# Scores of all 16 heads per key block in four 32-row strips, with the sums folded on GpSimd

## The diff under test

A step is now a key block: 125 keys by all 16 heads, 1,792 columns in four PSUM banks, as four 32-row strips of two heads, once for each group. The score buffer is single; of the heads in a block, those in banks 0 and 1 go ScalarE's way (maxima of one bank at a time) and those in banks 2 and 3 the way of subtraction. For the sums of the latter GpSimd adds the two halves of the queries and VectorE reduces what is left. The value products of a block come two blocks later. Their operands and the query operand are laid out anew for strips of two heads. The projections move in TensorE's order: bank `J[0]` now serves the third value projection and the output projection, bank `J[1]` the turns and the query projection, bank `J[2]` the keys and the first two value projections. The residual of a batch comes two batches later and its turn three later. The router's logits are computed with the activations as weights, which needs no copies and turns.

```diff
-RING = 4
+PRING, VRING = 3, 2
-RT = 2
+RT = 4
-        S = [bank[0:KR, 2 * k:2 * k + 2, 0:4 * TQ] for k in range(2)]
+        S = bank[0:KR, 0:RT, 0:4 * TQ]
...
-            def scores(s, u):
-                g, kt, n = u // KT, u % KT, 6 * s.b + u
...
-                if KIND[u - 2] == "A":
-                    wait(pe, exp_done, n - 1)
-                else:
-                    wait(pe, sub_done, split(n - 1))
-                for r in range(RT):
-                    rows = slice(RW * r, RW * (r + 1))
-                    last = mm(S[u % 2][:, r, :], kT[s.par][rows, g, kt * KR:(kt + 1) * KR],
-                              qbd[s.par][rows, g, :, :], start=True, stop=True, tile_position=(RW * r, 0))
+            def scores(b, kt):
+                n = KT * b + kt
...
+                wait(pe, expa_done, n)
+                wait(pe, sub_done, n)
+                for g in range(G):
+                    for r in range(RT):
+                        rows = slice(RW * r, RW * (r + 1))
+                        last = mm(S[:, r, g * HR * TQ:(g + 1) * HR * TQ], kT[b % 2][rows, g, kt * KR:(kt + 1) * KR],
+                                  qbd[b % 2][rows, g, :, :], start=True, stop=True, tile_position=(RW * r, 0))
+                last.then_inc(qk_done, 1)
...
+            def project_o(b):
+                pe.wait_ge(oT_ready, b + 1)
+                pe.wait_ge(v_sb, min(2 * b + 4, 2 * B))
...
+                    last = mm(J[0][0:TQ, 0:E], oT[:, g, :], wo_s[:, g, :], start=(g == 0), stop=(g == G - 1))
...
+            def step(b):
...
+                if has(b):
+                    scores(b, 0)
+                if has(b - 1):
+                    values(b - 1, 1)
+                if has(b - 3):
+                    turn_xn2(b - 3)
+                if has(nxt):
+                    project_k(nxt, 0)
+                if has(b):
+                    wait(pe, x2_ready, b - 1)
+                    project_v(b, (2,), J[0])
...
+                if has(b):
+                    scores(b, 1)
+                if has(b - 1):
+                    values(b - 1, 2)
+                if has(nxt):
+                    project_k(nxt, 1)
+                    project_q(nxt)
...
+                if has(b):
+                    scores(b, 2)
+                    values(b, 0)
+                if has(nxt):
+                    pe.wait_ge(k_sb, G * nxt + G)
+                    project_v(nxt, (0, 1), J[2])
...
+                if has(b - 1):
+                    project_o(b - 1)
...
+                if has(b + 2):
+                    turn_x(b + 2)
...
+            def exps(b, kt):
+                n = KT * b + kt
+                wait(act, pv_done, n + 1 - PRING)
+                for h in range(HA):
+                    if h % 4 == 0:
+                        act.wait_ge(maxa_done, 2 * n + h // 4 + 1)
+                    last = nc.scalar.activation(prob[n % PRING][:, h, :], S[:, h // 4, (h % 4) * TQ:(h % 4 + 1) * TQ],
+                                                ACT.Exp, bias=mx[n % 2][:, h:h + 1], accum_out=zz[n % 2][:, h:h + 1])
+                last.then_inc(expa_done, 1)
+                act.wait_ge(sub_done, n + 1)
+                nc.scalar.activation(prob[n % PRING][:, HA:H, :], prob[n % PRING][:, HA:H, :], ACT.Exp).then_inc(expb_done, 1)
...
+            def maximum(b, kt):
...
+                for r in range(2):
+                    nc.vector.tensor_reduce(m[:, r, :], heads[:, r, :, :], AX.X, ALU.max, negate=True).then_inc(maxa_done, 1)
+                nc.vector.tensor_reduce(m[:, 2:4, :], heads[:, 2:4, :, :], AX.X, ALU.max).then_inc(maxb_done, 1)
+                dve.wait_ge(maxb_done, n + 1)
+                wait(dve, pv_done, n + 1 - PRING)
+                nc.vector.tensor_tensor(prob[n % PRING][:, HA:H, :].rearrange("k (r h) q -> k r h q", r=2), heads[:, 2:4, :, :],
+                                        m[:, 2:4, :].unsqueeze(3).to_broadcast([KR, 2, 4, TQ]), ALU.subtract).then_inc(sub_done, 1)
...
+            def one_over_sum(b, kt):
+                n = KT * b + kt
+                dve.wait_ge(half_done, n + 1)
+                nc.vector.tensor_reduce(zz[n % 2][:, HA:H], half, AX.X, ALU.add).then_inc(sum_done, 1)
...
+                nc.vector.reciprocal(rz[n % 2], zz[n % 2]).then_inc(rz_ready, 1)
...
+            def step(b):
...
+                if has(b):
+                    maximum(b, 0)
+                if has(b - 1):
+                    one_over_sum(b - 1, 2)
+                if has(b - 2):
+                    residual(b - 2)
+                if has(b):
+                    maximum(b, 1)
+                    one_over_sum(b, 0)
+                if has(b - 1):
+                    pick_heads(b - 1)
...
+                if has(b):
+                    maximum(b, 2)
+                    one_over_sum(b, 1)
+                    add_bv(b, (2,), J[0])
+                if has(b + 1):
+                    add_bv(b + 1, (0, 1), J[2])
...
+            def fold_sums(b, kt):
+                n = KT * b + kt
+                pool.wait_ge(expb_done, n + 1)
+                wait(pool, sum_done, n)
+                nc.gpsimd.tensor_tensor(half, prob[n % PRING][:, HA:H, 0:TQ // 2], prob[n % PRING][:, HA:H, TQ // 2:TQ], ALU.add
+                                        ).then_inc(half_done, 1)
```

More of the change, by code:

```diff
@@ L32 @@
 KT, KR = 3, 125
-UNITS = G * KT
-KIND = "ABABAB"
+PAIRS = B * KT
+HA = 8
 NE, FF = 8, 1024
@@ L128, in build @@
         qbd = [late.take(P, G, HR, TQ) for _ in range(2)]
-        prob = [late.take(KR, HG, TQ) for _ in range(RING)]
+        prob = [late.take(KR, H, TQ) for _ in range(PRING)]
+        half = late.take(KR, HB, TQ // 2)
+        vs = [late.take(KR, H, D) for _ in range(VRING)]
         qs = [late.take(P, G, TQ) for _ in range(2)]
@@ L139, in build @@
         xnT = early.take(P, EC, TQ)
-        vs = [early.take(KR, P) for _ in range(RING)]
         bvb = early.take(KR, E)
@@ L143, in build @@
         b2b = early.take(TQ, E)
-        mx = [early.take(KR, HG) for _ in range(2)]
-        zz = [early.take(KR, HG) for _ in range(2)]
-        rz = [early.take(KR, HG) for _ in range(2)]
+        mx = [early.take(KR, H) for _ in range(2)]
+        zz = [early.take(KR, H) for _ in range(2)]
+        rz = [early.take(KR, H) for _ in range(2)]
         st1, mv1 = early.take(TQ, B, 6), early.take(TQ, B, 2)
@@ L200, in build @@
         XTp, Yp = bank[:, 6, :], [bank[:, 7, :], bank[:, 5, :]]
-        in_ctx, in_xn = late.whole[:, ctx_at:ctx_at + 2 * EC * TK], work[:, 0:2 * E]
-        LOGITS = [(4 * k, 4, in_ctx[0:NE, 4 * k * TQ:4 * (k + 1) * TQ], J[1 - k % 2]) for k in range(3)]
-        LOGITS += [(B - 4, 3, in_xn[0:NE, 0:3 * TQ], bank[:, 0, :]), (B - 1, 1, in_xn[0:NE, 3 * TQ:4 * TQ], bank[:, 1, :])]
+        LG = J[2][0:TQ, 0:B * NE]
         cst_in, gates_in, small_in = sem("cst_in"), sem("gates_in"), sem("small_in")
@@ L237, in build, with has, phase1 @@
         comb1, comb2, out_stored = sem("comb1"), sem("comb2"), sem("out_stored")
[L239 to L260, removed]
+        def has(b, lo=0, hi=B - 1):
+            return lo <= b <= hi
+        def phase1(step):
+            for b in range(-1, B + 3):
+                step(b)
         def tiles_loop(engine, tile_step):
@@ L310, in load_for_later @@
                                  zeros.unsqueeze(1).to_broadcast([P, TILES, E])).then_inc(slots_zeroed, 16)
-            def step(s):
-                b = s.b
-                if s.has(0, B - 3):
+            def step(b):
+                if has(b, 0, B - 3):
                     sp.wait_ge(v_ps, 2 * b + 2)
-                    sp.dma_start(ctx_s[s.par], ctxT[b + 2]).then_inc(ctx_in[s.par], 16)
-                if s.has(-1, B - 2):
+                    sp.dma_start(ctx_s[b % 2], ctxT[b + 2]).then_inc(ctx_in[b % 2], 16)
+                if has(b, -1, B - 2):
                     sp.dma_start(pieces[:, b + 1, :], w2[b + 1]).then_inc(w_in, 16)
@@ L320, in step @@
                     load_for_later(b)
-                if s.has(2, B + 1):
+                if has(b - 2):
                     sp.wait_ge(xn2_ready, b - 1)
-                    sp.dma_start(xn2_d[b - 2], xn2[s.par]).then_inc(xn2_stored[s.par], 16)
-            phase1(sp, step)
+                    sp.dma_start(xn2_d[b - 2], xn2[b % 2]).then_inc(xn2_stored[b % 2], 16)
+            phase1(step)
             def stage_rows(b):
@@ L408, in values @@
[L408 to L423, removed]
+                    pe.wait_ge(qbd_ready, G * b + G)
+                    pe.wait_ge(k_sb, G * b + G)
+                wait(pe, expa_done, n)
[5 more added lines that the diff above has]
+                                  qbd[b % 2][rows, g, :, :], start=True, stop=True, tile_position=(RW * r, 0))
@@ new lines, in scores, with values @@
+                last.then_inc(qk_done, 1)
+            def values(b, kt):
+                n = KT * b + kt
+                pe.wait_ge(expa_done, n + 1)
+                pe.wait_ge(expb_done, n + 1)
+                pe.wait_ge(vs_ready, n + 1)
```

(288 more changed lines are left out.)

251 lines of the change are left out of this document (13 added, 238 removed).

## The computation

```python
# b=16 batches, tq=112 queries, tk=375 keys, E=256, H=16 heads of D=16
q = (layernorm(x) @ Wq + bq)      # -> b, H, tq, D
k, v = ctx @ Wkv + bkv            # -> b, H, tk, D
scores = einsum('bhqd,bhkd->bhqk', q, k) / sqrt(D)
attn = softmax(scores, axis=2)    # over the queries
x = x + tanh(g0) * (einsum('bhqk,bhkd->bhqd', attn, v) @ Wo + bo)
n = layernorm(x)
x = x + tanh(g1) * (shared_ffn(n) + top2_of_8_experts(n))
```

## The kernel as it stood

| what | value |
|---|---|
| median of three runs | 694.92 us |
| the profiled execution, its time | 695.52 us |
| the profiled execution, its span | 693.5 us |
| TensorE busy over the span | 647.2 us (93%) |
| VectorE busy | 314.8 us (45%) |
| ScalarE busy | 333.9 us (48%) |
| GpSimd busy | 202.3 us (29%) |

### Profiler output for the unedited kernel

The page is one execution under the profiler, slowest core; times in us unless marked ns, Lnnn a source line. Parts: engine busy times, 40 slices in busy tenths (PEclk is TensorE's granted clock), DMA queues, the critical chain, the costliest instruction groups (busy, mean ns, idle before and its releaser), DMA issues.

```text
span 693.5 us, 13135 instructions
## 1 busy us (share of the span) xinstructions
PE 647.2 (93%) x4043; PEld 473.0 (68%) x4044; DVE 314.8 (45%) x579; ACT 333.9 (48%) x1302; POOL 202.3 (29%) x281
## 2 busy tenths in 40 slices
PE   4899999999999999979996999999999999999997
PEld 3344444444444444426894999999999999998996
DVE  1988888999988889884201000000000000000072
ACT  2667777777777777763130433333334333342230
POOL 2434544444444444431573000000000000001771
PEclk9999999999999999997999899999999999999999
DMA  8414921111111110005464555554555545540352
GB/s 214 136 46 136 311 75 45 45 45 45 46 45 46 45 52 16 4 12 183 135 187 152 202 194 179 165 204 166 186 184 165 205 166 179 192 151 30 94 152 67
DMA packets 40299, 84.97 MB, mean 123 GB/s; under 512 B 5365, under 2 KB 26562, under 8 KB 35650
## 3 DMA queue, kind: packets, MB, share of 16 engines
q1 hardware_dynamic: 36384, 76.76, 33.7%
q0 software_dynamic: 3072, 7.34, 3.5%
q10 hardware_dynamic: 802, 0.36, 0.2%
HBM read 67.93 MB, written 16.52 MB: 122 GB/s over the span
## 4 chain that ended last, share of the span: by engine, by line
PE 64%; DVE 9%; POOL 9%; ACT 7%; issue 7%; DMA 3%; ACTq 0%; SPq 0%; POOLq 0%; DVEq 0%
PE bank L613 18%; PE bank L626 17%; PE bank L404 8%; ACT W L685 6%; PE bank L457 6%; DVE work L808 5%; POOL slots_d L1070 4%; POOL W L1076 4%; PE bank L415 4%; PE bank L506 4%; PE bank L499 2%; DMA work<-in_bv 2%; PE bank L604 1%; PE bank L576 1%; PE bank L443 1%
## 5 line engine op out<-in xcount | busy, mean ns | idle before, releaser
L685 ACT ACTIVATE W<-bank,work 125x112 f32<-125x112 f32 x384 | 129.7, 369 | 13.5 <-DVE work L808 11.7
L613 PE MATMUL bank<-work,W 128*128 128x128 f32 x1120 | 132.3, 277 | 0.0
L613 PEld LDWEIGHTS bank<-work,W 128*128 128x128 f32 x1120 | 129.5, 194 | 0.1
L957 DVE TENSOR_TENSOR work<-bank,b_s 128x256 f32<-128x256 f32 x35 | 14.9, 425 | 247.5 <-PE bank L626 247.5
L626 PE MATMUL bank<-W,work 128*128 x560 | 126.5, 379 | 0.0
L755 ACT ACTIVATE work<-bank,b_s 128x128 f32<-128x128 f32 x280 | 79.8, 368 | 75.5 <-PE bank L613 75.5
L404 PE MATMUL bank<-W 64*125 64x448 f32 x384 | 98.8, 590 | 16.8 <-ACT W L685 15.0
L626 PEld LDWEIGHTS bank<-W,work 128*128 128x128 f32 x560 | 103.8, 190 | 12.7
L1076 POOL DMA_INDIRECT W<-y_d,slot_i x32 | 31.2, 974 | 275.6 <-DMA y_d<-work 266.1
L808 DVE TENSOR_REDUCE work<-bank 125x8 f32<-125x896 f32 x96 | 103.0, 1073 | 13.8 <-PE bank L404 13.1
L685 ACT ACTIVATION_READ_ACCUMULATOR W<-bank,work 125x1 f32 x384 | 85.3, 222 | 0.0
(11 more groups left out here) (105 smaller groups left out, 633.6 us busy)
## 6 DMA issues: line engine op xcount, KB each, us to landing
W<-in_w SPq DMA_DIRECT2D x35, 1024.0 KB, 4.7
W<-in_w SPq DMA_DIRECT2D x32, 256.0 KB, 3.5
W<-in_ctxT SPq DMA_DIRECT2D x16, 375.0 KB, 3.0
slots_d<-W SPq DMA_DIRECT2D x1, 4480.0 KB, 17.7
work<-slots_d SPq DMA_DIRECT2D x35, 128.0 KB, 2.0
y_d<-work SPq DMA_DIRECT2D x35, 128.0 KB, 1.7
WS<-in_ws SPq DMA_DIRECT2D x4, 512.0 KB, 5.7
xall<-in_x SPq DMA_DIRECT2D x4, 448.0 KB, 13.9
```

Of the source, the lines that this page charges most:

```text
L613: last = mm(Hp[par][:, f // 4, (f % 4) * P:(f % 4 + 1) * P], W1[par][:, c * FF + f * P:c * FF + (f + 1) * P], xT[par][:, c, :], start=(c = ...
L685: last = nc.scalar.activation(prob[ring(s.par, u)][:, hh, :], S[u % 2][:, hh // 4, (hh % 4) * TQ:(hh % 4 + 1) * TQ], ACT.Exp, bias=mx[u % ...
```

## A guess before measuring

TensorE bounded the stage before; after it, chains waiting on VectorE, the single score buffer and a shared bank make a batch 18.4 us, 0.5 more: 8 us over 16 batches, some 3 back, so 700 us, range 682 to 718.

## On the chip

Change in run time: +2.8%.

The kernel takes 714.38 us (median; 713.89 to 715.29), 1.0284 times the kernel before, 95% interval [1.0263, 1.0306]: 19.6 us slower. The profiled execution has a span of 712.7 us. The router's first row comes at 338.15 us where it came at 321.18, so 17 us of the loss arise in the attention and its drain and some 2 us behind them.

The account below looks back on a forecast made before the run.

Parts of the forecast that it names:

- The bound before: Attention stage before the change: TensorE bounds it, busy 128.5 us of a 137.6 us stretch; VectorE follows with 123.4 us.
- the saving on both: Per batch: four score strips save TensorE 2 to 2.8 us; folding the sums saves VectorE 1.4 us.
- The sum of a batch: Attention batch as three block chains with bank and score-buffer waits: 6.6, 4.9 and 6.9 us, 18.4 us together, 0.5 more.
- The base: Attention batch before the change: 17.9 us, from 46 maxima, six a batch, in a 137.6 us stretch.
- the 3 us that were to come back from the first batches and the router: First two batches lack the residual wait and the router loses its turns: some 3 us back.
- The way to the other side: Attention: bank waits hide, VectorE's 14.7 us plus idle time sets a 16.2 us batch: 668 us; faster by over 0.3%: 0.32.

## Afterwards

### Why the prediction had the direction right and the size wrong

Predicted were 700 us, 5 us more than before; measured are 714.38 us, 19.6 us more. The direction and the range (682 to 718) held. The main cause of the loss is that TensorE waits twice a batch for the one PSUM bank that the third value projection and the output projection share: VectorE empties it only behind the next block's maxima, subtraction, sum and reciprocal. The waits are 2.11 us and 1.18 us, and behind the first the granted clock falls in most batches. With the residual alone moved ahead of the maxima the kernel took 683.3 us, with the bias alone moved 690.0 us, with both 669.4 us, against 695.4 us for the kernel before. The forecast had these waits in its sum. What it missed is the clock behind them (some 8 us) and the end of the pipeline with the shared network's start (5 us lost, where it had 3 us gained).

- The bound before, TensorE with VectorE close behind, and the saving on both were right. A block's scores as four strips take TensorE 0.96 us (forecast 1.0 to 1.3) where two units took 1.92; a sum takes VectorE 0.61 us where it took 1.08, so 1.4 us less a batch, as forecast (half of three times 1.08 would be 1.6); the fold takes GpSimd 1.14 us, and VectorE had no idle time ahead of the sum that it feeds (0.0 us from 100 to 237.6 us). From its own numbers the forecast's saving on TensorE is 1.9 to 2.8 us a batch, not 2 to 2.8; measured are 2.9. The Trainium skill (TensorEngine Tiling (Array Packing), section Theoretical Speedup) gives up to four times for four row tiles; the trace shows 0.96 us from start to start against 1.92, twice, and the two strips of before already ran side by side.
- The sum of a batch was right at the full clock: forecast 18.4 us, of which 6.6, 4.9 and 6.9 us for the three blocks. With TensorE's wait filled by repeated key projections the clock stayed at 1.00 and a batch took 18.45 us (6.73, 4.67 and 7.05). Undisturbed batches of the change itself take 18.45 us too.
- The step that failed first is that sum's silent assumption of a full clock. After the wait for the residual TensorE was granted 0.54 of full speed in one such stretch, which is its lower level of 1.2 GHz for nearly all of it, and the first scores behind the wait took up to 1.87 us in place of 1.04, the value projection ahead of them up to 1.84 (2.07 in the last batch) in place of 1.13. That happened in 9 of the 14 batches that have the wait. From the third batch to the fifteenth (second block to second block) a batch took 19.15 us on average, 0.7 us over 18.45, which over the twelve batches is some 8 us. Filling the wait gave back 6.9 us. The Trainium skill (TensorE: Matmul & The Clock Gate, Part 1) names two levels, 1.2 and 2.4 GHz, chosen by how busy the engine has been lately; this trace agrees on the levels, with 1.00 in the undisturbed stretches and 0.50 from 320.4 to 325.1 us.
- The base was 0.1 us off: the forecast divided the stretch by its maxima and had 17.9 us a batch; two batches of the kernel before are 18.04 us apart. So the order of the work cost 0.4 us a batch, 5 us in twelve, not 0.5.
- The step that failed next is the 3 us that were to come back from the first batches and the router: 3 us were lost up to the router's start instead. The credit itself came about: the first two batches took 36.2 us, 0.7 less than two of 18.45, and from the last value products to the router it takes 8.7 us where it took 11.0. (How much of these 2.4 us is the router's missing turns is open, as the granted clock there was 0.88 in place of 0.55.) But the sum had no term for the piece ahead of it. From the last maxima to the last value products it takes 10.7 us where it took 5.3: the last block, with its fold, takes VectorE 6.2 us from the maxima to the sum where the last unit took 3.2, and the last value products then stand behind other work on TensorE at the lower clock, a group of the router's products that takes 4.65 us among it. Together, from the last maxima to the router, that is 19.4 us where it took 16.3.
- The shared network behind the router lost too: its first group of matmuls (32 records) holds TensorE 8.55 us where it held it 6.41, at a granted clock of 0.71 in place of 1.00. The forecast had no term for that either.
- Together, from the traces: 5 us of order and 8 us of clock in twelve batches, 3 us from the last maxima to the router, 2 us in the shared network, which is 18 of the 19 us between the two spans. Of the rest, the first scores of the third batch came 1.05 us earlier than before (54.04 against 55.09 us), and the batches at both ends of the twelve lost some 1.6 us; the last wait for the bank is 3.39 us.
- The way to the other side, a batch that VectorE's own work sets because the bank's waits hide, did not come by itself. It is what moving the residual and the bias made: a batch of 15.70 us (forecast 16.2; its own terms, 14.7 us of work and 1.85 of idle time, give 16.5) and 669.4 us (forecast 668). That the times agree to 1.4 us is luck: 2.34 us a batch under 18.04 would be 37 us in sixteen, and 26 us came out.

### What to carry to other kernels

When a change makes two results share a buffer, look where the engine that empties it has that work in its own order: here two operations of some 0.4 us each, placed behind 4 us of other work, cost more than the whole change saved, and moving them gained 45 us. A sum of durations for a chain with new waits on TensorE should carry a second line at the lower clock, for the work that follows the waits, and the end of the pipeline needs a term of its own. And a stage whose busiest engine fell from 93% to 78% while the time grew is to be read by its waits, not by its work.

### What the runs showed of the hardware that was not expected

The clock did not follow a single wait. A wait of 2.11 us was followed by 1.2 GHz in some batches and by 2.4 GHz in others of the same run, with the same work around it. With the 1.18 us wait of the preceding block removed, a wait of 1.6 to 2.0 us remained in every batch and the granted clock was 1.00 over the whole stretch from 100 to 237.6 us, but two earlier batches of that run had the lower clock behind waits of 1.74 and 1.87 us. What decides between the two was not found. Needless matmuls in the wait made the kernel 6.9 us faster.
